# A new order of slots for four chunks in a twelve-stage decoder, with the filler counts that follow

## The edit

Only two tables differ: the string of turns, and the counts of fillers. Each chunk still has its 127 slots in the same sequence; the interleaving of the four is another, and the arena's places and the bank sequence are computed from it. Fillers go from 419 ahead of 62 products to 270 ahead of 45. In the new string chunk 2 has its last slot at position 475 of 508 (before: 495), and chunk 3 its spm stage at positions 390 to 443 (before: 400 to 442), its big stage at 471 to 496 (before: 466 to 496). Chunk 2's big stage lies at 400 to 453 (before: 395 to 453), chunk 1's x3 at 403 to 444 (before: 396 to 443).

```diff
--- before.py
+++ after.py
@@ -43,15 +43,13 @@
 ROUND = 1.5 * 2.0 ** 23
 
 FILLERS = {
-    "last.max": 30, "in.xT0": 12, "ret.s0.3": 11, "ret.s0.4": 1, "ret.s0.7": 7, "ret.xT0": 9, "x0.s0.0": 4,
-    "cos.xT0": 10, "ret.s1.2": 1, "ret.s1.6": 8, "ret.yT1": 10, "x0.hT1.0": 1, "x0.pn1.1": 4, "x0.xT1": 4,
-    "big.hT0.1": 2, "big.m0.6": 12, "big.hT0.6": 12, "big.hT0.7": 8, "big.m0.12": 2, "big.m0.14": 12,
-    "big.hT0.15": 1, "big.xT0": 6, "spm.xT1": 4, "x2.hT1.1": 11, "x2.xT1": 6, "big.hT1.1": 2, "big.m1.2": 2,
-    "moe0.xT2": 6, "big.m1.4": 3, "moe1.xT2": 10, "x3.s1.0": 4, "ret.s3.3": 2, "spm.xT2": 6, "x2.hT2.0": 2,
-    "x2.s2.0": 8, "x2.hT2.1": 3, "x0.s3.0": 1, "x0.s3.1": 2, "x0.pv3.0": 2, "x0.pv3.1": 2, "x0.pn3.1": 1,
-    "lora.xT2": 12, "big.m2.0": 8, "big.m2.4": 6, "big.hT2.4": 7, "big.hT2.6": 2, "big.m2.8": 1, "cos.xT3": 8,
-    "big.m2.9": 12, "one.xT3": 5, "big.m2.11": 12, "big.m2.12": 4, "x3.hT2.0": 12, "x3.hT2.1": 2, "x2.s3.0": 5,
-    "x2.hT3.1": 3, "x2.xT3": 10, "lora.xT3": 9, "big.m3.13": 4, "big.xT3": 44, "x3.hT3.0": 5, "x3.oT3": 4,
+    "in.xT0": 12, "ret.yT0": 12, "ret.y.out0": 3, "ret.xT0": 12, "x0.hT0.0": 3, "x0.pn0.1": 3, "x0.oT0": 4,
+    "x0.xT0": 2, "ret.yT1": 10, "moe0.xT0": 3, "ret.yT2": 2, "x0.oT3": 6, "spm.xT1": 4, "lora.xT0": 8, "one.xT3": 6,
+    "x2.pv1.1": 2, "x2.o.out1": 4, "x2.xT1": 7, "x2.oT2": 2, "x2.o.out2": 3, "x2.xT2": 7, "moe1.xT3": 2,
+    "x3.oT0": 4, "lora.xT2": 2, "big.xT1": 12, "x3.hT1.0": 7, "spm.xT3": 7, "x2.hT3.0": 2, "x2.pv3.1": 2,
+    "x2.pn3.1": 3, "x3.hT2.0": 7, "x2.xT3": 5, "lora.zT3": 5, "x3.pn2.1": 3, "x3.oT2": 5, "x3.o.out2": 3,
+    "big.hT3.0": 11, "big.xT3": 35, "x3.hT3.0": 3, "x3.hT3.1": 2, "x3.pv3.1": 3, "x3.pn3.1": 3, "x3.oT3": 4,
+    "x3.o.out3": 3, "last.max": 22,
 }
 ENDS = ["ret", "x0", "moe0", "cos", "one", "moe1", "spm", "x2", "lora", "big"]
 
@@ -63,11 +61,11 @@
 CHAIN = [stage for stage, slots in STAGE_SLOTS.items() for _ in range(slots)]
 
 TURNS = (
-    "00000000000000001010011000101011101010101010012012120120220122200202120101002021010210130231031011020121312011"
-    "23231202120133013320020103203200130300203111102321312130210232013232313122012120223201011230101100201231012310"
-    "21313013131223131321032012320312201312220110123123202101321103131320102030000023020210201300000230200201232103"
-    "22230222302202020132101301210111112111110120011102110032311133331212133232232323231231232323112132222312232331"
-    "21313233332332323233333232332332322333333333333333233322333333333333"
+    "00000000000000010101010100001011101001010101010010202100101220121202102121020202011121210012013012323310202123"
+    "02103021330201201013323213021130320101001003212102302130120213231100312123121212332301132323201020130102023102"
+    "11313132321130302021023231032023333311231230100123032131302122103022012110002100121021002302032232333002021313"
+    "20200202012102020321322011210112031111111100120101100102101032313321112331211222132322322132232212223213221312"
+    "31231333332332323223233233222233233233333333333333333333333333333333"
 )
```

## What the kernel has to compute

```python
x = norm(x + retention(x))                       # ret
x = norm(x + cross_attention(x, ctx, mask0))     # x0
x = norm(x + mixture_of_experts(x, top 2))       # moe0
x = norm(x + cosine_attention_and_mlp(x))        # cos
x = norm(x + cross_attention_1_head(x, ctx))     # one
x = norm(x + mixture_of_experts(x, top 1))       # moe1
x = norm(x + sparsemax_attention(x))             # spm (a sort of the scores)
x = norm(x + cross_attention(x, ctx))            # x2
x = norm(x + lora_experts(x))                    # lora
x = norm(x + attention_32_heads(x))              # big
x = norm(x + cross_attention(x, ctx, mask3))     # x3
x = norm(x + ternary_product(quantised(x)))      # last: one scale for all of x
```

## Where the time went without the edit

| what | before |
|---|---|
| time, median of 3 (all) | 1374.38 us (1373.9, 1374.38, 1377.98) |
| profiled execution, span | 1375.3 us |
| TensorE matmuls busy | 1265.2 us, 92%, 11172 instructions |
| VectorE busy | 909.5 us, 66% |
| ScalarE busy | 680.9 us, 50% |
| GpSimd busy | 224.6 us, 16% |
| fillers (line 491) | 419 matmuls, 105.9 us of the TensorE time |
| mean granted clock | 0.971 |

### Its profile

One profiled execution on the slowest core, in us unless ns is written; L12 is line 12 of the kernel. 1 busy time (PEld: TensorE's weight loads), 2 busy tenths in 40 slices (PEclk: granted clock), 3 DMA queues, 4 the chain that ended last, 5 costly groups with the idle time before them and its releaser, 6 DMA issues. The chain is left out here.

```text
span 1375.3 us, 28404 instructions
## 1 busy us (share of the span) xinstructions
PE 1265.2 (92%) x11172; PEld 858.1 (62%) x11172; DVE 909.5 (66%) x2384; ACT 680.9 (50%) x1287; POOL 224.6 (16%) x313
## 2 busy tenths in 40 slices
PE   6799989999999999999999899999998998799885
PEld 3557766777676767776656566666765565566552
DVE  5652753545668868888796677555689767555365
ACT  2334355344545454355656336765365453377414
POOL 4221121020112010021110121012201012201122
PEclk9899999999999999999999899999999999899987
DMA  7002101211111102020000000000000000000000
GB/s 287 4 17 62 47 1 31 62 47 47 32 47 47 39 24 61 19 60 1 2 1 2 1 2 16 2 2 9 17 1 1 1 2 1 1 2 2 1 1 31
DMA packets 23291, 35.64 MB, mean 26 GB/s; under 512 B 4584, under 2 KB 12920, under 8 KB 22904
## 3 DMA queue, kind: packets, MB, share of 16 engines
q1 hardware_dynamic: 23160, 33.83, 7.9%
HBM read 32.77 MB, written 1.05 MB: 25 GB/s over the span
## 5 line engine op out<-in xcount | busy, mean ns | idle before, releaser
L2167 DVE TENSOR_REDUCE arena<-banks 128x4 f32<-128x1024 f32 x128 | 150.6, 1218 | 71.7 <-PE banks L1999 71.4
L1281 PEld LDWEIGHTS banks<-WE,arena 128*128 128x128 f32 x1536 | 180.0, 192 | 24.1 <-issue 23.0
L1325 ACT ACTIVATE arena<-banks,BC 128x512 f32<-128x512 f32 x192 | 129.4, 687 | 124.1 <-PE banks L1265 123.9
L1281 PE MATMUL banks<-WE,arena 128*128 128x128 f32 x1536 | 182.2, 276 | 0.0
L1265 PE MATMUL banks<-XT,WE 128*128 128x512 f32 x384 | 177.1, 597 | 0.0
L1365 DVE SCALAR_TENSOR_TENSOR R<-banks,arena,R 128x128 f32<-128x128 f32 x256 | 72.0, 344 | 129.2 <-PE banks L1281 128.6
L2147 ACT ACTIVATE arena<-banks 128x1024 f32<-128x1024 f32 x128 | 125.3, 1022 | 34.5 <-PE banks L2023 34.4
L2238 POOL TENSOR_TENSOR arena<-arena 128x256 f32<-128x256 f32 x56 | 46.1, 824 | 429.7 <-ACT arena L2129 429.7
L600 ACT COPY arena<-banks 128x512 f32<-128x512 f32 x108 | 62.0, 589 | 105.6 <-PE banks L595 35.1
L1265 PEld LDWEIGHTS banks<-XT,WE 128*128 128x128 f32 x384 | 68.4, 190 | 65.3 <-issue 63.8
L491 PE MATMUL banks<-ones 128*128 128x512 bf16 x419 | 105.9, 394 | 2.0 <-POOL ident L408 2.0
(11 more groups left out here) (309 smaller groups left out, 2224.9 us busy)
## 6 DMA issues: line engine op xcount, KB each, us to landing
WE<-in_weights SPq DMA_DIRECT2D x64, 256.0 KB, 2.9
WE<-in_weights SPq DMA_DIRECT2D x64, 128.0 KB, 2.2
WS<-in_weights SPq DMA_DIRECT2D x1, 2368.0 KB, 12.2
RW<-in_rows SPq DMA_DIRECT2D x1, 1032.0 KB
XALL<-in_x SPq DMA_DIRECT2D x4, 256.0 KB, 10.1
out_dram<-arena SPq DMA_DIRECT2D x4, 256.0 KB, 2.3
WS<-in_weights SPq DMA_DIRECT2D x1, 900.0 KB, 7.7
WS<-in_weights SPq DMA_DIRECT2D x1, 645.0 KB, 7.0
```

Of the source, the lines that this page charges most:

```text
L1281: ins = PE.matmul(v[:, tile(t)], self.HT[:, e % 2, j, tile(t)], self.W[:, (8 * i + e) % RING, 1, j], start=j == 0, stop=j == self.J - 1)
L1325: A.activation(self.HT[:, e % 2, j], psum.view(f"{self.L}.h{i}.{e}.{j}"), ACT.Relu, bias=bcol(self.p + "_b1", e * self.J + j))\
L2167: V.tensor_reduce(big.mx[:, 2 * pair:2 * pair + 2], v, AX.X, ALU.max, negate=True).then_inc(dve.read(f"big.m{i}.{n}.{pair}"), 1)
```

## Expected

The prediction took TensorE to bound the kernel, 1265.2 of 1375.3 us being matmuls. Its sum was written 1374 - 22 (fillers after discount) - 2 (big stage), rounded to 1350 us, range 1322 to 1384 us.

## Measured

The edit saved 0.56% of the run time.

| what | before | after |
|---|---|---|
| time, median of 7 runs each on one chip | 1377.98 us (1373.9 to 1380.0) | 1370.09 us (1367.25 to 1372.83) |
| ratio after to before | | 0.9944, 95% interval 0.9927 to 0.9961 |
| profiled execution, span | 1375.3 us | 1367.7 us |
| TensorE matmuls busy | 1265.2 us | 1248.1 us |
| fillers among them | 105.9 us (419) | 72.0 us (270) |

The change is faster by 0.56%, some 8 us. The forecast was 24 us.

What follows compares the result with a forecast made beforehand.

Steps and rivals of the forecast that it cites:

- That only the time without a product changes: On TensorE, whole run: no product goes away, so a slot order can act only on about 216 us without a product.
- The other term: Middle of the run: up to 33 us of fillers go, discounted by a third, leaving 22 us.
- That the start stays as it was: Start: about 45 fillers keep their numbers and one chunk's chain is alone in either order, so no change expected.
- The price of the fillers: Middle of the run: 149 fillers go, each 0.22 us of TensorE's time, together 33 us.
- the fillers that go as waste if the gaps close: Middle of the run: if the new order really closes the gaps the fillers filled, up to 33 us are lost, to 1341 us.
- That chunk 3's sort, chunk 2's big and chunk 1's x3 still overlap, with VectorE nearly full: Where these stages overlap as before, removed fillers may leave idle time; the 33 us gain is discounted by a third.
- Chunk 3's big stage almost alone: Chunk 3's big stage: now runs almost alone, where some overlap had TensorE at 96%; charged 2 us.
- The end as before: From chunk 3's last big products on: about 86 fillers keep their numbers, one chunk's chain alone, so no change expected.

## Review

### Why 24 us were forecast and 8 us came

**The outcome.** The new order is 0.56% faster (ratio 0.9944, interval 0.9927 to 0.9961) because its interleaving leaves TensorE less time without a product, and not because it has fewer fillers: idle time and fillers together fell from 216.0 to 191.6 us, and with every filler outside the start and the end left out of both kernels, the new order took 1382.0 and the old one 1391.4 us, 9.4 us apart, about as far as the kernels as they are. It is only 8 us because the products, of which none changed, took 16.8 us longer: 76 instead of 46 us of them ran at half clock. At equal work, that is where the same sum of product time is done, the new order gains 28 us between 150 and 840 us of the run and 10 us after 1030 us; it loses 12.7 us in its first 150 us, mostly by the clock, and 18 us from 840 to 1030 us, mostly by waiting.

**That only the time without a product changes.** This step failed. The forecast took the products' 1159.3 us as fixed, since no product goes away, and its sum had no term for them; they took 1176.1 us. Half of the 30 us that more of them ran at 1.2 GHz is 15 us, which accounts for nearly all of the 16.8 us. The other term held: 33 us of fillers less a third, 22 us, against 33.9 us of fillers less 9.5 us of idle time that came back, 24.4 us. So 24.4 us were won and 16.8 us lost, 7.6 us in the profiled spans.

**That the start stays as it was.** This is where most of that loss arose. The forecast argued that the number of fillers there hardly changes and that one chunk's chain is alone there in either order. Chunk 1 in fact joins at position 15 or 16 of the 508. The number of fillers is about the same (63 and 61 in the first 120 us), but their places are not: 28 of them had stood among the score products of chunk 0's and chunk 1's retention, and the new table has none there. In their place come waits of 3.70 and 3.03 us for VectorE, and behind each the granted clock is at half, from 20.6 to 37.7 us and from 82.1 to 99.2 us; the second stretch falls on the first dense products, eight of which took 6.20 instead of 3.70 us. Split into products, fillers and waiting, the loss of some 12.5 us is 9.6 us of longer products, 2.0 of fillers and 0.9 of waiting. With those 28 taken out, the old order took 0.49% longer (interval 0.27% to 0.71%), 7 us. With 31 fillers put among those scores in the new order (19 as in the old one, 12 more) its profiled span fell from 1367.7 to 1361.5 us, and the lead of 6 us held from 96 us of the run to its end; the medians do not part the two (ratios to the old order 0.9935 and 0.9944). Those 6 us are about half of the loss. The other 6.8 us stayed; whether they belong to the order of the first slots or to the fillers, of which this start has 92 and the old one 63, is open.

**The price of the fillers.** 149 fillers at 0.22 us were to give 33 us of TensorE's time; the profile shows 33.9 us less (105.9 and 72.0), and 50 in a row take 10.95 us. The price was right. But time out of fillers is no time out of the run: what a filler does to the clock of the products behind it was priced at nothing. The Trainium skill (TensorE: Matmul & The Clock Gate, "HAM oscillation — how this bites in real kernels") takes the wall time lost to the low clock as half of the time spent in it. At the start of the two orders this case's traces agree: 37.6 instead of 17.1 us at half clock, half of which difference is 10.3 us, and products that took 9.6 us longer. With the 31 fillers put among the scores 24 us of half clock went; half is 12 us, and products took 6.1 us and waits 4.6 us less, from which the fillers took 4.7 us back. At a wait of 9.79 us that ends at 991 us nothing of it is left: with 38 more fillers ahead of that wait, the half-clock stretch of 10.2 us behind it went and one of 6.8 us came a little later. Half of the difference would be 1.7 us, and the span changed by 0.2 us; the 2.7 us that TensorE was ahead at 995 us were gone at 1001 us, in waits for VectorE.

**What the middle fillers are for.** The forecast treated the fillers that go as waste if the gaps close. They are not waste where gaps stay: without its 269 middle fillers the old order took 16.9 us longer (1391.4 against 1374.5), with some 59 us less of filler time (269 at 0.22 us).

**That chunk 3's sort, chunk 2's big and chunk 1's x3 still overlap, with VectorE nearly full.** This doubt was right, and its discount, a third of 33 us, was about right for the whole run (9.5 us of idle time came back). At the place itself more came: of the 18 us lost between 840 and 1030 us about 15 are idle time. There the old order had four dense moe1 slots of chunk 3 between chunk 1's last big products and the transpose that waits for its norm; the new order has run those earlier, starts the sort sooner, and leaves TensorE 2.75 us of fillers and 9.79 us of waiting. The gap looks like the loss, but closing it gained nothing: filled with 50 fillers the span stayed at 1367.5 us, and the next products waited 2.29 and 1.96 us for VectorE. With the sort's operands moved behind chunk 1's last big products the gap halved and the run became 8 us longer in the traces. So VectorE's queue, with the sort in it, sets the pace of that stretch. That the missing moe1 products alone make the 18 us is argued from the two orders and was not tried.

**Chunk 3's big stage almost alone.** The forecast called this a charge of 2 us, but its sum subtracts it: 1374 - 22 + 2 would be 1354 us, not 1350. From 1250 to 1300 us there are 46.12 us of TensorE time instead of 47.88, at full clock in both, the size of the charge; but the two kernels are not at the same work then, and at equal work no loss is seen from there on.

**The end as before.** It did not stay either, in the forecast's favour: from the mark of 1000 us of products on, the new order's lead grows from 1.6 to 7.6 us. Part of that may be the clock, which was at 1.00 instead of 0.92 from 1300 to 1340 us. The forecast had no term for these 6 us, so that the change came out no smaller is luck.

### What to carry to other kernels

When work is reordered, compare the traces at equal work, not at equal time: the sum of the gains and losses hides both. Do not take the time of unchanged products as fixed; split it by the granted clock before and after. A count of fillers says little, since what one is worth depends on what follows its wait: ahead of dense products that TensorE itself limits, 6 us of them were worth 7 us of the run, and ahead of a wait for another engine's queue 8 us of them were worth nothing. Before filling or moving a gap, look whether the next instructions behind it wait for the engine that made it.

### What the runs showed that was not expected

In the traces, a half-clock stretch at the start is worth its price to the end of the run: the 5.9 us won by 96 us were still 6.2 us at 1350 us, although VectorE sets the pace of a stretch in between (the medians show less, 1.2 us by the ratios). At the gap of 991 us, by contrast, TensorE was 2.7 us ahead at 995 us and had given it all back by 1001 us. What differs is that the early lead had moved VectorE too: its line 1129 behind the sort's first steps stands at 992.25 us with fillers put into the retention of chunks 0 and 1, at 998.45 us without, and at 998.17 us with the gap filled.
